# Pixel part two banks at a time on row halves and column groups of the array, squares of the image by GpSimd as products in SBUF

**Trace summary.** How to read it: one execution, slowest core, us unless ns; L and a number is a source line. 1 busy time by engine, 2 the same in 40 slices (tenths; PEclk the granted TensorE clock), 3 DMA queues, 4 the chain that set the end, 5 groups by cost and what they waited for, 6 DMA issues and landing times. The chain is left out here.

```text
span 7316.5 us, 158908 instructions
## 1 busy us (share of the span) xinstructions
PE 5840.0 (80%) x64322; PEld 3879.1 (53%) x64322; DVE 3925.4 (54%) x5799; ACT 3820.7 (52%) x6527; POOL 252.3 (3%) x36
## 2 busy tenths in 40 slices
PE   4887887887887878879878939999996657994775
PEld 3664754745746646737736713333332446993553
DVE  6666566566556665665565560000003675554888
ACT  3555556455555565575465536666665224442342
POOL 0000000000000000000000000000000000000000
PEclk9888888888888888888888879999998676775887
DMA  2101101101111101101101110000000000000000
GB/s 87 47 31 54 54 24 54 54 25 54 54 40 64 51 28 54 51 28 54 51 28 53 51 31 2 2 2 2 2 2 1 0 0 3 5 5 14 0 0 13
DMA packets 31643, 214.11 MB, mean 29 GB/s; under 512 B 20144, under 2 KB 24624, under 8 KB 25520
## 3 DMA queue, kind: packets, MB, share of 16 engines
q1 hardware_dynamic: 30960, 204.36, 7.2%
HBM read 198.68 MB, written 6.93 MB: 28 GB/s over the span
## 5 line engine op out<-in xcount | busy, mean ns | idle before, releaser
L1071 ACT ACTIVATE E<-att_ps 128x512 f32<-128x512 f32 x1278 | 750.3, 593 | 356.9 <-PE att_ps L1022 356.7
L357 PE MATMUL PS<-SQ,tab 128*128 128x512 f32 x1280 | 748.6, 675 | 183.9 <-ACT SQ L516 96.0
L455 PE MATMUL PS<-tab,TT 96*128 96x128 f32 x4096 | 791.2, 274 | 0.0
L454 PE MATMUL PS<-Z,conv_now 128*128 128x128 f32 x4096 | 790.0, 274 | 0.0
L454 PEld LDWEIGHTS PS<-Z,conv_now 128*128 128x128 f32 x4096 | 650.5, 190 | 200.2 <-issue 192.5
L1034 PE MATMUL att_ps<-E,X 64*64 64x512 f32 x5112 | 727.6, 607 | 27.2 <-ACT E L1071 17.6
L579 DVE SCALAR_TENSOR_TENSOR Z<-PS,vecs_now,RS 128x512 f32<-128x512 f32 x640 | 478.8, 748 | 501.4 <-ACT RS L520 500.1
L1022 PE MATMUL att_ps<-queries,XP 64*64 64x512 f32 x5112 | 727.2, 597 | 23.9 <-issue 13.6
L455 PEld LDWEIGHTS PS<-tab,TT 96*128 96x128 f32 x4096 | 619.9, 191 | 0.0
L516 ACT ACTIVATE SQ<-PS,vecs_now 128x512 f32<-128x512 f32 x640 | 434.2, 681 | 253.5 <-PE PS L455 204.9
L1086 DVE COPY sums_feature<-att_ps 128x512 f32<-128x512 f32 x18 | 12.5, 692 | 935.6 <-PE att_ps L1034 935.6
(11 more groups left out here) (256 smaller groups left out, 10408.6 us busy)
## 6 DMA issues: line engine op xcount, KB each, us to landing
WS<-in_spec SPq DMA_DIRECT2D x32, 4608.0 KB, 14.8
ZW<-in_pix SPq DMA_DIRECT2D x9, 4096.0 KB, 13.4
HML<-in_weights SPq DMA_DIRECT2D x1, 2760.0 KB, 9.5
result<-H SPq DMA_DIRECT2D x1, 2240.0 KB, 12.0
hid<-in_txt SPq DMA_DIRECT2D x4, 308.0 KB, 3.9
att<-mha_of SPq DMA_DIRECT2D x64, 17.8 KB
att<-mha_of SPq DMA_DIRECT2D x64, 17.5 KB
hid<-TT SPq DMA_DIRECT2D x64, 16.0 KB
```

Source lines behind the costliest of these rows:

```text
L357: pe.matmul(PS[:, YB + v % VB, :], t("mean"), SQ[:, v % YB, :], start=True, stop=True).then_inc(var_done, 1)
L454: pe.matmul(block, conv[:, :], pixels(ZT, c)[:, HBLK * k:HBLK * k + HBLK, :], start=True, stop=False)
L455: mm = pe.matmul(block, TT[0:HBLK * KRI, g, 4 * j + k, :], table, start=False, stop=True)
L1071: act.activation(E[:, j % 4, :], ps[:, j % 4, :], ACT.Exp, accum_out=SUM[:, j, bass.ds(n, 1)]).then_inc(weighed, 1)
```

**Starting point.**

| what | value |
|---|---|
| time, median of 3 runs | 7321.06 us (7317.29 to 7336.42) |
| profiled execution's own time | 7318.27 us |
| its span | 7316.5 us |
| PE busy / granted clock over the span | 80% / 0.849 |
| DVE, ACT, POOL busy | 54%, 52%, 3% |

**Task.**

```python
h = layer_norm(x @ fc0_w + fc0_b, ln0_g, ln0_b)
h = jnp.transpose(h, (0, 3, 1, 2))
for i in range(LAYERS):                                 # 4
    w1 = w1r[i] + 1j * w1i[i]
    w2 = w2r[i] + 1j * w2i[i]
    x1 = spectral_conv(h, w1, w2)                       # rfft2, 12x12 modes of two corners mixed over channels, irfft2
    x2 = jnp.einsum('bchw,oc->bohw', h, conv_w[i]) + conv_b[i][None, :, None, None]
    h = jnp.transpose(x1 + x2, (0, 2, 3, 1))
    h = layer_norm(h, ln_g[i], ln_b[i])                 # over the 32 channels of a pixel, eps 1e-5
    if i < LAYERS - 1:
        h = gelu(h)
    h = jnp.transpose(h, (0, 3, 1, 2))
```

**Patch.** The pixel part takes 8 pairs of banks (`NP`), 1,024 neighbouring pixels each, in place of 16 chunks. ScalarE copies a pair from PSUM into `Z` with the bias added, GpSimd multiplies that part of `Z` by itself, and the mean is taken by four matmuls that write 32 partitions each, so that one PSUM bank holds the variances of 1,024 pixels in 256 columns, each of them on 8 partitions. ScalarE and VectorE make the root and its Newton step on these 256 columns, four matmuls on halves of the rows (64 partitions) spread it to the channels, and VectorE multiplies `Z` by it from two banks. The inverse table is split into halves of the rows as well: its rows are 2 x 64 in place of 96, with the modes padded from 12 to 16. GELU and transposes go by parts of 1,024 pixels, and `along_w` waits for all of them. GpSimd changes the sign of the mixing weights between two of its norms. Blocks that are taken out are printed above.

```diff
-    iw = np.zeros((HBLK, MODES, 2, HBLK, SIDE))
+    iw = np.zeros((2, 2, 16, 2, 2, SIDE))
     weight = np.where(ky == 0, 1.0, 2.0)[:, None] / PIX
-    for h in range(HBLK):
-        iw[h, :, 0, h] = weight * np.cos(aw).T
-        iw[h, :, 1, h] = -weight * np.sin(aw).T
+    for h in range(2):
+        iw[:, h, :MODES, 0, h] = weight * np.cos(aw).T
+        iw[:, h, :MODES, 1, h] = -weight * np.sin(aw).T
+    gather = np.zeros((TILE_IMG, CH, TILE_IMG, 8))
+    spread = np.zeros((2, 2, 2, TILE_IMG, 8, TILE_IMG, CH))
+    for b in range(TILE_IMG):
+        gather[b, :, b] = 1.0 / CH
+        for half in range(2):
+            spread[half, :, half, b, 0, b] = 1.0
...
-            dve.tensor_scalar(q("gain"), q("gain"), -1.0, None, ALU.mult).then_inc(negated, 1)
+            dve.tensor_scalar(q("gain"), q("gain"), -0.5, None, ALU.mult).then_inc(negated, 1)
...
-        YB, VB = 5, 3
-        LAG = 2
+        NP = 8
+        PAIR = 2 * CHUNK
+        PER_T = PIX // PAIR
+        CASE = CHUNK // 2
+        FINISH_AT = {6: range(0, 4), NP + 1: range(4, NP)}
+        TURN_AT = {7: range(0, 3), 8: range(3, 4), NP + 2: range(4, NP)}
...
-        T = sb("T", [P, TILES, SIDE, MODES, 2])
+        T = sb("T", [P, TILES, SIDE, 16, 2])
...
-        SQ = sb("SQ", [P, YB, CHUNK])
-        RS = sb("RS", [P, YB, CHUNK])
+        SQ = sb("SQ", [P, 4, CHUNK])
+        RS = sb("RS", [P, 4, CHUNK])
...
-        WIDE = SIDE // 2
-        JN = CHUNKS // 2
         rows_of = lambda a: a.rearrange("p (h w) -> p h w", w=SIDE)
...
+        def part(A, p):
+            g, q = p // PER_T, p % PER_T
+            return A[:, g, PAIR * q:PAIR * q + PAIR]
+        def rows_by_two(A, p):
+            return part(A, p).rearrange("p (k e n) -> p e k n", e=2, n=2 * SIDE)
+        roots = RS[:, :, :].rearrange("p (o a) (b n) -> p o (a b) n", o=2, b=2)
...
+            def norm(n):
+                for p in range(NP):
+                    pool.wait_ge(y_kept, n * NP + p + 1)
+                    if p >= 2:
+                        pool.wait_ge(var_made, n * NP + p - 1)
+                    pool.tensor_tensor(SQ[:, 2 * (p % 2):2 * (p % 2) + 2, :].rearrange("p a n -> p (a n)"), part(Z, p), part(Z, p), ALU.mult).then_inc(squared, 1)
+            with pool.Fori(0, n_oct) as octet:
+                norm(octet * NORMS)
+                with pool.Fori(0, LAYERS) as layer:
+                    pool.wait_ge(weights_in, (octet * LAYERS + layer) * 16 + 16)
+                    pool.tensor_tensor(WS[:, :, 0:CH], WS[:, :, 0:CH], t("sign").unsqueeze(2).broadcast_to([P, MODES * MODES, CH]), ALU.mult).then_inc(weights_signed, 1)
+                    norm(octet * NORMS + 1 + layer)
         @block.tensor
         def _(pe):
...
+            def norm(n, make, case_free=None):
+                for s in range(NP + 2):
+                    if s < NP:
+                        if s >= 2:
+                            pe.wait_ge(y_kept, n * NP + s - 1)
+                        make(s).then_inc(y_made, 1)
+                    if 1 <= s <= NP:
+                        p = s - 1
+                        if p < 2 and case_free is not None:
+                            case_free(4 + p)
+                        if p >= 2:
+                            pe.wait_ge(rooted, n * NP + p - 1)
+                        pe.wait_ge(squared, n * NP + p + 1)
+                        for j in range(4):
+                            frm = SQ[:, 2 * (p % 2) + j // 2, CASE * (j % 2):CASE * (j % 2) + CASE]
+                            mm = pe.matmul(PS[32 * j:32 * j + 32, 4 + p % 2, 0:CASE], t("gather"), frm, start=True, stop=True)
+                        mm.then_inc(var_made, 1)
+                    if s >= 2:
+                        p = s - 2
+                        if p == 0 and case_free is not None:
+                            case_free(6)
+                            case_free(7)
+                        if p >= 1:
+                            pe.wait_ge(norm_done, n * NP + p)
+                        pe.wait_ge(rooted, n * NP + p + 1)
+                        for half in range(2):
+                            for e in range(2):
+                                rows = slice(64 * e, 64 * e + 64)
+                                mm = pe.matmul(PS[:, 6 + e, CASE * half:CASE * half + CASE], t(f"spread{half}")[rows, :], roots[rows, p % 2, 3, :], start=True, stop=True)
+                        mm.then_inc(spread_made, 1)
             def first(octet):
-                def make(c):
-                    pe.wait_ge(pix_split, octet * NCH + c + 1)
-                    return pe.matmul(PS[:, c % YB, :], fc0c[:, :], pixels(PIXELS, c), start=True, stop=True)
+                def make(p):
+                    pe.wait_ge(pix_split, octet * NCH + 2 * p + 2)
+                    for e in range(2):
+                        mm = pe.matmul(PS[:, 2 * (p % 2) + e, :], fc0c[:, :], rows_by_two(PIXELS, p)[:, e, :, :], start=True, stop=True)
+                    return mm
                 return make
...
-                pe.wait_ge(turned, it * HALVES + TILES)
-                pe.wait_ge(scaled, n * NCH)
-                pe.wait_ge(corrected, n * NCH)
+                pe.wait_ge(turned, (it + 1) * NP)
                 pe.sem_inc(passed, 1)
                 for group in range(GROUPS):
...
+                    for v in range(2):
+                        along_w(group, v)
...
-                        mm = pe.matmul(PS[0:HBLK * KRI, u, P * k:P * k + P], src, t("center"), start=True, stop=True)
+                        mm = pe.matmul(PS[:, u, P * k:P * k + P], src, t("center"), start=True, stop=True)
...
+                def both(p):
+                    if p < 2:
+                        bank_kept(2 * p)
+                        bank_kept(2 * p + 1)
+                    g, q = p // PER_T, p % PER_T
+                    for e in range(2):
+                        pe.matmul(PS[:, 2 * (p % 2) + e, :], conv[:, :], rows_by_two(Z, p)[:, e, :, :], start=True, stop=False)
                     for k in range(4):
-                        block = PS[:, c % YB, P * k:P * k + P]
-                        pe.matmul(block, conv[:, :], pixels(ZT, c)[:, HBLK * k:HBLK * k + HBLK, :], start=True, stop=False)
-                        mm = pe.matmul(block, TT[0:HBLK * KRI, g, 4 * j + k, :], table, start=False, stop=True)
+                        for e in range(2):
+                            rows = slice(64 * e, 64 * e + 64)
+                            mm = pe.matmul(PS[:, 2 * (p % 2) + e, P * k:P * k + P], TT[rows, g, 4 * q + k, :], t("iw")[rows, :], start=False, stop=(k == 3))
                     return mm
-                norm(n, both)
+                norm(n, both, bank_kept)
...
-                def finish(k):
-                    act.wait_ge(norm_done, n * NCH + JN * (k + 1))
-                    act.activation(half_of(ZT, k), half_of(ZT, k), func, bias=vecs[:, 2:3], scale=vecs[:, 1:2]).then_inc(z_done, 1)
                 act.wait_ge(vecs_ready, n + 1)
...
+                for s in range(NP + 2):
+                    if s < NP:
+                        act.wait_ge(y_made, n * NP + s + 1)
+                        two = PS[:, 2 * (s % 2):2 * (s % 2) + 2, :].rearrange("p e (k n) -> p e k n", n=P)
+                        act.activation(rows_by_two(Z, s), two, ACT.Identity, bias=vecs[:, 0:1]).then_inc(y_kept, 1)
+                    if 1 <= s <= NP:
+                        p = s - 1
+                        act.wait_ge(var_made, n * NP + p + 1)
+                        if p >= 2:
+                            act.wait_ge(rooted, n * NP + p - 1)
+                        act.activation(roots[:, p % 2, 0, :], PS[:, 4 + p % 2, 0:CASE], ACT.Abs_reciprocal_sqrt, bias=epsb[:, 0:1]).then_inc(rough, 1)
+                    if func is not None:
+                        for p in FINISH_AT.get(s, ()):
+                            act.wait_ge(norm_done, n * NP + p + 1)
+                            act.activation(part(Z, p), part(Z, p), func, bias=vecs[:, 2:3], scale=vecs[:, 1:2]).then_inc(z_done, 1)
...
+                for s in range(1, NP + 3):
+                    p = s - 1
+                    mine, var = roots[:, p % 2, :, :], PS[:, 4 + p % 2, 0:CASE]
+                    if 0 <= s - 2 < NP:
+                        dve.wait_ge(spread_made, n * NP + s - 1)
+                        dve.tensor_tensor(part(Z, s - 2), part(Z, s - 2), PS[:, 6:8, :].rearrange("p a n -> p (a n)"), ALU.mult).then_inc(norm_done, 1)
+                    if p < NP:
+                        dve.wait_ge(rough, n * NP + p + 1)
+                        dve.scalar_tensor_tensor(out=mine[:, 1, :], in0=var, scalar=LN_EPS, in1=mine[:, 0, :], op0=ALU.add, op1=ALU.mult).then_inc(half_root, 1)
+                        dve.wait_ge(half_root, n * NP + p + 1)
+                        dve.tensor_tensor(mine[:, 2, :], mine[:, 1, :], mine[:, 0, :], ALU.mult).then_inc(bettered, 1)
+                        dve.wait_ge(bettered, n * NP + p + 1)
```

(51 more changed lines are left out.)

**Estimate beforehand.** TensorE was taken to set the pace; 2 us gained in 24 GELU layers, 3 in 8 last layers, 1 lost in 8 opening norms: about 64 us, less 10 for TensorE's clock, giving 7,265 us, range 7,130 to 7,420.

**Effect.** Slower: a run takes 2.4% more time than it did.

The kernel with the change takes 7495.94 us (median of 4 runs, 7489.81 to 7501.45) against 7321.21 us before (7317.29 to 7336.42): the ratio is 1.0235, with a 95% interval of 1.0217 to 1.0252. It is 175 us slower.

The account below looks back on a forecast made before the run.

Parts of the forecast that it names:

- The step that failed: Pixel part: VectorE needs some 2.6 us a pair of banks, so it doesn't bind.
- The rival named: GpSimd's squares take twice as long beside VectorE, every step waits over 1 us: about 7,550 us; slower overall had 0.28.
- the squares: GpSimd squares 1,024 elements per pair of banks in 1.75 us, inside the roughly 4 us that TensorE leaves.
- Two banks: TensorE's steady pace in the pixel part: 4.4 to 4.8 us with gaps, in place of 5.3 us.
- the spread: TensorE's matmuls spreading the root to the channels, per pair of banks: 0.95 us.
- the convolution: TensorE's convolution per pair of banks: keeps its 1.75 us.
- the inverse table: TensorE's inverse table matmuls per pair of banks: 1.2 to 1.7 us.
- A GELU layer: Each of 24 layers with GELU gains 2 us.
- the transform along w: Its first half no longer overlaps the pixel part's tail: some 1.7 us given back.
- The last layer with the head: Each of the 8 last layers gains 3 us.
- The opening norm: Each of the 8 opening norms loses 1 us.
- TensorE's clock: 10 us of the summed gain left for TensorE's clock in a longer idle tail.

**Why the prediction was wrong.**

**The main cause.** The change moved GpSimd's 7.87 us sign product from the start of the pixel part, where VectorE was idle, into its tail, where VectorE then has products with two SBUF inputs on the path. Such a product stands still until GpSimd is done: 7.79 us in place of 0.43 in three layers of each octet, and 6.0 us in most of the opening norms. With some 2.0 us stretches beside GpSimd's squares in the opening norms, VectorE's products were held for 250 us in the changed kernel, against 47 us in the kernel before. Keeping one operand of these products in PSUM, with nothing else altered, brought the time to 7221.23 us beside 7302.59 us for the kernel before, a ratio of 0.9885; keeping them in SBUF and delaying the sign product to behind the last product gave 0.995; and delaying the sign product in the kernel before, with none of the change's new work, gave 1.0236, where the change had 1.0235. Some 30 us of the loss lie behind the octets, in instructions that the change leaves alone, and their cause stays open.

The Trainium skill, page "SBUF — State Buffer", section "Who interferes with whom", says that a VectorE instruction with two SBUF inputs contends with a GpSimd instruction that reads SBUF, that the pair of ports which the two share is an exclusive lock, and that the order of issue decides which of them blocks. The traces agree: the product began 0.35 us after GpSimd's and ended 0.27 us after it.

**The step that failed** was "VectorE needs some 2.6 us a pair, so it doesn't bind". The work was sized right (1.22 us and three times 0.43 us), but as if an operation's duration did not depend on what GpSimd does at that moment. The sign product, the longest operation of GpSimd, wasn't placed in time at all, though the diff has it behind the last square; the sum held no term for it, and it held VectorE's products for 225 of the 250 us.

**The rival named** was half right. It had VectorE and GpSimd slow each other, but by the squares, in every step, for 7,550 us. In the layers the squares took 1.9 us, as estimated within a tenth (1.75), and held no product. VectorE's first small product, which reads one operand from PSUM, ran beside them at its usual 0.42 us, and the second, with both inputs in SBUF, began 0.13 us or more after they had ended:

```profile
961.43 1.90 POOL L354 TENSOR_TENSOR SQ<-Z 128x1024 f32<-128x1024 f32 x1 [2.75 <-ACT Z L546]
...
963.01 0.42 DVE L610 SCALAR_TENSOR_TENSOR RS<-PS,RS 128x256 f32<-128x256 f32 x1
963.47 0.43 DVE L612 TENSOR_TENSOR RS<-RS 128x256 f32<-128x256 f32 x1
```

So the rival stayed away by a margin that the prediction had not worked out, which is luck. Only in the eight opening norms did squares and products collide, for 5.7 us in each, some 46 us in all.

**What held.** Two banks were forecast at 4.4 to 4.8 us in place of 5.3, and took 4.64. Within that, the spread was sized too low (0.95 us, where eight matmuls at the rate of the 64-row matmuls of the kernel before give 1.17; it took 1.07), and so was the convolution (1.75 us; it took 1.91), while the inverse table took 1.09, under its range. With the collisions gone, in the kernel with one operand in PSUM (means over the whole execution, worked out from the timelines):

- A GELU layer took 98.6 us in the mean of 24, against 100.3 before: 1.7 us gained where 2 were forecast. Its pixel part, from the first convolution to the last transpose, fell by 3.5 us (57.45 to 53.97), and the stretch ahead of it grew by 1.8, about what was counted for the transform along w that no longer starts in the tail (1.7). That this transform is the reason was not tested by itself.
- The last layer with the head took 171.9 us in the mean of seven octets against 174.2: 2.3 gained where 3 were forecast.
- The opening norm was forecast to lose 1 us. It took 45.1 us against 46.0 in the first octet of the kernel before, the only one without a collision, so it gained 1.

In all octets that is some 67 us (24 x 1.7, 8 x 2.3, 8 x 1) where 48, 24 and a loss of 8, together 64, were forecast: near, with the opening norms wrong in sign. The other seven opening norms of the kernel before took 52.3 us, and losing their collisions gave back some 44 us more.

Second octet, us, between VectorE's copies of a layer's vectors, worked out from the timelines:

| stretch | before | after | one operand in PSUM | sign product later |
|---|---|---|---|---|
| opening norm | 52.6 | 56.5 | 45.1 | 50.8 |
| one of the next three layers, mean | 99.8 | 105.4 | 98.65 | 98.1 |
| last layer and head | 174.2 | 173.2 | 171.0 | 173.6 |
| octet | 526.3 | 546.0 | 512.0 | 518.6 |

The forecast of 54 us gained (64 less 10 for TensorE's clock) was for a kernel free of these collisions. That kernel took 81 us less than the kernel before, but not by the sum alone. In the profiled executions, which lie 89 us apart, it gained 108 us from VectorE's first copy to its last (4037.8 to 3929.3), 44 of them from collisions for which the sum had no term; VectorE's first copy came 8 us earlier; and it lost 27 us behind the last copy (3195.8 to 3222.8), in work that the change leaves alone.

**What the trace of before had shown.** The third product of a chunk (Z from SQ and Z, both in SBUF) had a mean of 755 ns, while every instance in the layer from 899.9 to 957.4 us took about 680:

```profile
L588 DVE SCALAR_TENSOR_TENSOR Z<-SQ,Z 128x512 f32<-128x512 f32 x635 | 475.9, 755 | 0.0
```

A mean above the usual instance asks for its maximum, which was 7.67 us, in the very place where GpSimd ran its sign product.

**What to carry to other kernels.**

Before work is given to GpSimd, or a GpSimd operation changes its place in the order, list the VectorE operations that can run at the same time and have both inputs in SBUF: on the path each can cost nearly the whole length of the GpSimd operation (7.79 of 7.87 us here). One operand in PSUM, or a wait that moves the GpSimd operation beside transposes, took the cost away here with the work left as it was. Price a move of a long off-path operation like added work, and compare mean with maximum in each group before its mean is trusted.

**What the runs showed of the hardware that was not expected.**

Not only products are held. In the kernel with the sign product behind VectorE's last product (641.10 to 648.97 us), four transposes from SBUF to SBUF ran beside it at their usual 4.62 us, but a copy of three columns, 0.13 us elsewhere, took 3.51 us and ended with it, as it did beside all 32 sign products:

```profile
641.10 7.87 POOL L361 TENSOR_TENSOR WS<-WS,tab 128x4608 f32<-128x4608 f32 x1 [12.31 <-DVE Z L608]
...
640.94 4.62 DVE L619 STREAM_TRANSPOSE ZW<-Z 128x1024 f32<-128x1024 f32 x4
645.48 3.51 DVE L640 COPY vecs_now<-prm 128x3 f32 x1
648.91 0.21 DVE L644 COPY conv_now<-prm 128x128 f32 x1
```

This cost nothing there, since VectorE's next work waited for TensorE until 649.76 us. The same page and section of the Trainium skill lists copies among the operations that can take both of VectorE's ports and so contend with GpSimd, and the trace agrees. That the transposes pass is what this trace shows.
